# A piece step ahead of the gate's logits, and list work and padding dealt out over several pieces, in a spiking-attention block with a routed feed-forward part

**Profiler page.** How to read it: one execution, slowest core, us unless ns; L and a number is a source line. 1 busy time by engine, 2 the same in 40 slices (tenths; PEclk the granted TensorE clock), 3 DMA queues, 4 the chain that set the end, 5 groups by cost and what they waited for, 6 DMA issues and landing times. The chain is left out here.

```text
span 514.1 us, 9844 instructions
## 1 busy us (share of the span) xinstructions
PE 347.0 (67%) x2634; PEld 292.5 (57%) x2634; DVE 386.9 (75%) x1404; ACT 293.6 (57%) x688; POOL 216.7 (42%) x233
## 2 busy tenths in 40 slices
PE   2585667465775476533578678699999999999100
PEld 2353435233543253222577577699999999999100
DVE  5678897999799879998775857566666666665296
ACT  3457573676474746454473573466666666667083
POOL 3000000055470075553755767755655565555300
PEclk9857776767577556755697899899999999999655
DMA  6901110112121124334212225222222222221399
GB/s 169 298 14 24 23 19 9 25 46 53 34 66 24 17 53 97 89 99 120 77 57 58 69 62 178 67 70 84 79 75 66 78 69 74 64 75 37 112 349 296
DMA packets 62198, 43.37 MB, mean 84 GB/s; under 512 B 29105, under 2 KB 56793, under 8 KB 62144
## 3 DMA queue, kind: packets, MB, share of 16 engines
q1 hardware_dynamic: 53696, 28.85, 21.3%
q0 software_dynamic: 6720, 12.97, 8.1%
q10 hardware_dynamic: 1728, 0.94, 0.6%
HBM read 22.09 MB, written 19.91 MB: 82 GB/s over the span
## 5 line engine op out<-in xcount | busy, mean ns | idle before, releaser
L520 POOL DMA_INDIRECT by_expert<-XG,place x98 | 100.0, 1020 | 184.6 <-DVE place L900 156.9
L505 POOL DMA_INDIRECT by_token<-osp,target x112 | 112.0, 1000 | 79.4 <-issue 79.1
L1379 PE MATMUL PS<-w_now,hid 128*128 128x128 f32 x896 | 110.9, 278 | 0.0
L1379 PEld LDWEIGHTS PS<-w_now,hid 128*128 128x128 f32 x896 | 107.0, 195 | 0.0
L627 ACT ACTIVATE hid<-PS,b1c 128x256 f32<-128x256 f32 x224 | 89.3, 476 | 26.3 <-PE PS L1368 22.3
L1366 PE MATMUL PS<-rows_high,w_high 128*128 128x256 f32 x224 | 70.5, 315 | 7.0 <-DVE rows_low L1001 3.4
L636 ACT ACTIVATE w_now<-W_s 128x512 f32 x56 | 35.4, 632 | 57.4 <-PE PS L1379 56.0
L1367 PE MATMUL PS<-rows_low,w_high 128*128 128x256 f32 x224 | 65.6, 293 | 0.0
L1368 PE MATMUL PS<-rows_high,w_low 128*128 128x256 f32 x224 | 65.5, 292 | 0.0
L1017 DVE TENSOR_TENSOR osp<-PS,b2b 128x256 f32<-128x256 f32 x56 | 23.7, 423 | 49.4 <-PE PS L1379 49.4
L1236 PE MATMUL PS<-xT,wT 128*128 128x392 f32 x96 | 59.5, 748 | 0.7 <-ACT xT L572 0.7
(11 more groups left out here) (178 smaller groups left out, 567.7 us busy)
## 6 DMA issues: line engine op xcount, KB each, us to landing
rows_in<-by_expert SPq DMA_DIRECT2D x56, 130.0 KB, 2.1
X<-in_x SPq DMA_DIRECT2D x7, 448.0 KB, 6.2
out<-X SPq DMA_DIRECT2D x7, 448.0 KB, 6.0
xT<-by_token SPq DMA_DIRECT2D x3, 896.0 KB, 7.4
xT<-in_L_ffn_W SPq DMA_DIRECT2D x4, 512.0 KB
by_token<-osp,target POOLq DMA_INDIRECT x112
H_all<-by_token SPq DMA_DIRECT2D x2, 896.0 KB, 11.8
W_s<-by_token SPq DMA_DIRECT2D x2, 896.0 KB, 11.8
```

The costliest lines, as they stand in the source:

```text
L505: pool.indirect_dma_start(by_token, bass.IndirectOffsetOnAxis(ap=target[b][:, a:a + 1], axis=0), rows_out[b][:, a, :], None, bounds_check= ...
L520: pool.indirect_dma_start(by_expert, bass.IndirectOffsetOnAxis(ap=place[g % SENDING][:, k, r:r + 1], axis=0), XG[g % SENDING][:, r, :], No ...
L1379: m = pe.matmul(PS[:, down_bank(j), a * 128:a * 128 + 128], hid[b % 2][:, hb, a * 128:a * 128 + 128], w2_now[b % 2][:, hb * C:hb * C + C], ...
```

**Old kernel.**

| what | value |
|---|---|
| median of 3 runs | 519.68 us (519.07 to 522.14) |
| the profiled execution | 515.99 us |
| its span, first to last instruction | 514.1 us |
| mean granted TensorE clock | 0.791 |
| busy: TensorE, VectorE, ScalarE, GpSimd | 67%, 75%, 57%, 42% of the span |

**Task.**

```
x = x + conv(layernorm(x))        # q, k, v, y, out: linear maps, each followed by a spiking
                                  # unit that carries a state over the 4 time steps
t = x;  n = layernorm(t)
gate = softmax(n @ Wg)            # 8 experts
topv, topi = top_k(gate, 2);  topv /= sum(topv) + 1e-6
scores = 0, but topv at topi
for e in 8 experts:
    out += (gelu(n @ W1[e] + b1[e]) @ W2[e] + b2[e]) * scores[:, e]     # 128 -> 512 -> 128
result = t + out
```

**Patch.** On TensorE, in the slots after the last block (17 to 19), the first of the slot's steps is issued behind `turn_out` and ahead of `logits`; it stood behind `logits`. On GpSimd a slot's finished steps would also be sent where the slot has no group to scatter. SP's four padding DMAs come one at a time behind fetches 14 to 17, and ScalarE's five behind pieces 10 to 14. On VectorE the counts, the rows done early, the later pieces' counts, their experts and their starts come one each behind steps 10 to 14, and the two products for the gate's weights behind step 31.

```diff
--- before.py
+++ after.py
@@ -81,7 +81,7 @@
     EARLY = -(-(2 * 128 * GATE_CUTS[EARLY_GATES] - E * (ROWS - 1)) // ROWS)
     B1_SLOT = 4
     W1_FROM = 11
-    PAD_AT = 15
+    PAD_AT = 14
 
     STEP_AT = {(16, 20): 0, (17, 9): 1, (17, 15): 2, (17, 21): 3, (18, 9): 4, (18, 15): 5, (18, 21): 6,
                (19, 9): 7, (19, 15): 8, (19, 21): 9}
@@ -427,16 +427,15 @@
             for j in range(DEEP):
                 fetch(j)
             reshape_y(BLOCKS - 1)
-            for j in range(DEEP, PAD_AT):
+            for j in range(DEEP, EARLY):
                 fetch(j)
-            sp.wait_ge(region_ready, 1)
-            pad_src = pad_rows[:]
-            for e in range(E // 2):
-                end = sp.value_load(region_end[0:1, e:e + 1], min_val=e * CAP, max_val=e * CAP + TOK)
-                sp.dma_start(by_expert[bass.ds(end, ROWS), :].rearrange("(p a) c -> p a c", a=HALVES),
-                             pad_src).then_inc(padded, 16)
-            for j in range(PAD_AT, EARLY):
-                fetch(j)
+                if j == PAD_AT:
+                    sp.wait_ge(region_ready, 1)
+                if 0 <= j - PAD_AT < E // 2:
+                    e = j - PAD_AT
+                    end = sp.value_load(region_end[0:1, e:e + 1], min_val=e * CAP, max_val=e * CAP + TOK)
+                    sp.dma_start(by_expert[bass.ds(end, ROWS), :].rearrange("(p a) c -> p a c", a=HALVES),
+                                 pad_rows[:]).then_inc(padded, 16)
             sp.wait_ge(pieces_ready, 2)
             sp.wait_ge(padded, 16 * (E + 1))
             scattered_until(GATES)
@@ -521,11 +520,14 @@
                             ap=place[g % SENDING][:, k, r:r + 1], axis=0), XG[g % SENDING][:, r, :], None).then_inc(scattered[g % SENDING], 16)
 
             for slot in range(-1, END):
+
+                finished = [k - 1 for k in steps_in(slot - 1)[-1:] + steps_in(slot)[:-1] if k]
                 for g in gate_group(slot, 1):
-
-                    steps_now = [k - 1 for k in steps_in(slot - 1)[-1:] + steps_in(slot)[:-1] if k]
                     n = GATED[g][1] - GATED[g][0]
-                    scatter(g, {j: 1 + i * (n - 1) // len(steps_now) for i, j in enumerate(steps_now)})
+                    scatter(g, {j: 1 + i * (n - 1) // len(finished) for i, j in enumerate(finished)})
+                if not gate_group(slot, 1):
+                    for j in finished:
+                        send(j)
             for j in range(max(STEP_AT.values()), PIECES):
                 send(j)
 
@@ -680,10 +682,12 @@
                 piece_on_act(j)
                 if j == PAD_AT - DEEP:
                     act.wait_ge(region_ready, 1)
-                    for e in range(E // 2, E):
-                        end = act.value_load(region_end[0:1, e:e + 1], min_val=e * CAP, max_val=e * CAP + TOK)
-                        act.dma_start(by_expert[bass.ds(end, ROWS), :].rearrange("(p a) c -> p a c", a=HALVES),
-                                      pad_rows[:]).then_inc(padded, 16)
+                if 0 <= j - PAD_AT + DEEP < E // 2:
+                    e = E // 2 + j - PAD_AT + DEEP
+                    end = act.value_load(region_end[0:1, e:e + 1], min_val=e * CAP, max_val=e * CAP + TOK)
+                    act.dma_start(by_expert[bass.ds(end, ROWS), :].rearrange("(p a) c -> p a c", a=HALVES),
+                                  pad_rows[:]).then_inc(padded, 16)
+                elif j - PAD_AT + DEEP == E // 2:
                     act.dma_start(by_expert[E * CAP:E * CAP + ROWS, :].rearrange("(p a) c -> p a c", a=HALVES),
                                   pad_rows[:]).then_inc(padded, 16)
             gate_exponents()
@@ -1085,12 +1089,11 @@
                 do(v.tensor_copy(done256[:, 0:1], early_upto[:, 0:1]))
                 chain(v.tensor_tensor(done256[:, 1:E], early_upto[:, 1:E], early_upto[:, 0:E - 1], ALU.subtract))
 
-            def later_pieces():
+            def later_counts():
 
                 do(v.tensor_scalar(count1[:, 2], count1[:, 1], float(ROWS), None, ALU.mult))
                 chain(v.scalar_tensor_tensor(count1[:, 4], done256[:, 0:E], -1.0 / ROWS, count1[:, 1], ALU.mult, ALU.add))
                 add_up(count1[:, 4], count1[:, 0])
-                find_experts(EARLY, PIECES, count1[:, 0])
 
             def later_starts():
 
@@ -1172,18 +1175,22 @@
             v.sem_inc(region_ready, 1)
 
 
-            step = max(STEP_AT.values())
-            piece_step(step + 1)
-            count_pieces(0)
-            early_rows()
-            piece_step(step + 2)
-            later_pieces()
-            piece_step(step + 3)
-            later_starts()
-            v.tensor_tensor(below[:], below[:], bc(ln[:, 1, 5, :]), ALU.mult).then_inc(gate_scaled, 1)
-            v.tensor_tensor(below2[:, 0], below2[:, 0], ln[:, 1, 5, :], ALU.mult).then_inc(gate_scaled, 1)
-            for k in range(step + 4, PIECES - AHEAD + 1):
+            first = max(STEP_AT.values()) + 1
+            for k in range(first, PIECES - AHEAD + 1):
                 piece_step(k)
+                if k == first:
+                    count_pieces(0)
+                elif k == first + 1:
+                    early_rows()
+                elif k == first + 2:
+                    later_counts()
+                elif k == first + 3:
+                    find_experts(EARLY, PIECES, count1[:, 0])
+                elif k == first + 4:
+                    later_starts()
+                elif k == EARLY + AHEAD:
+                    v.tensor_tensor(below[:], below[:], bc(ln[:, 1, 5, :]), ALU.mult).then_inc(gate_scaled, 1)
+                    v.tensor_tensor(below2[:, 0], below2[:, 0], ln[:, 1, 5, :], ALU.mult).then_inc(gate_scaled, 1)
             for j in range(PIECES - AHEAD, PIECES):
                 add_b2(j, j % DEEP)
 
@@ -1408,6 +1415,10 @@
                     ring_item(it)
                 if 1 <= slot <= BLOCKS:
                     key_value(slot - 1)
+                late_steps = steps_in(slot)
+                if slot > BLOCKS:
+                    for k in late_steps[:1]:
+                        piece_products(k)
                 for g in range(G):
                     if slot == share1_slot[g]:
                         logits1(g)
@@ -1421,8 +1432,7 @@
                     ring_item(it)
                 if 1 <= slot <= BLOCKS:
                     query(slot - 1)
-                late_steps = steps_in(slot)
-                for k in late_steps[:-1]:
+                for k in late_steps[1:-1]:
                     piece_products(k)
                 for it in ring[slot][1]:
                     ring_item(it)
```

**Forecast.** Bound: late TensorE steps idle VectorE, then GpSimd, whose backlog delays `target` of piece 13. 8.1 us (release) minus 2.0 (dealt list) is 6.1: 515.99 becomes 509.9, plus 3.7 to the median gives 513.6, range 509 to 517.5.

**Effect.** New time over old: 0.9845, so faster.

The changed kernel took 511.53 us (median of 4 runs, 509.81 to 513.54) against 520.68 for the kernel before (519.07 to 522.14, 4 runs): a ratio of 0.9845, 95% interval 0.9803 to 0.9886. In a second set, with more runs, it was 511.02 (510.71 to 511.57) against 519.06 (516.7 to 521.65): 0.9836, 0.9813 to 0.986, 8.0 us between the medians. Forecast were 513.6, in a range of 509 to 517.5. The two profiled executions differ by 6.2 us of span (514.1 and 507.9); forecast for that were 6.1.

What follows compares the result with a forecast made beforehand.

Steps and rivals of the forecast that it cites:

- TensorE's first step: TensorE, slots 17 to 19: one step ahead of the logits brings VectorE out of slot 19 9.91 us earlier.
- The choice of the full clock: TensorE, slots 17 to 19: steps taken at 3.44 us; low clock throughout would give VectorE 7.7 us, not 9.91.
- GpSimd is the narrow place: GpSimd's backlog of scatters and sends shifts by 8.1 us, less than VectorE's 9.9; VectorE idles at targets 12 and 13.
- Release: VectorE's `target` of piece 13, let go by a GpSimd send: from 326.80 to 318.7 us, 8.1 earlier.
- One sign: GpSimd's pauses in slots 17 to 19 would be below 1 us if the forecast was right.
- The longer DMAs: GpSimd DMAs starting during VectorE's two-input subtraction take longer; new timing could give +0.9 to -0.7 us, taken as 0.
- The dealt list: VectorE's later-piece list, dealt out behind the release, delays `up` 16: cost 1.0 to 2.0 us, taken as 2.0.
- The sum: Whole kernel: 6.1 us earlier, 509.9 profiled; 3.7 from profiled to median 519.68 carried over, giving 513.6.
- Padding: SP's and ScalarE's pad DMAs, spread one per piece: priced at 0, since GpSimd ends last.
- Rival (a): The release does not end last; VectorE's whole 9.9 us arrives: 509.8, to 508.5. Chance 0.15.
- (b): TensorE's first step no earlier in one or two slots; GpSimd shifts by 4 to 5: 516 to 517. Chance 0.2.
- (c): Slower: GpSimd is set by each group's places, the release does not move, list costs remain: 520.7 to 521.7. Chance 0.08.

Runs made afterwards that it cites:

- e7: The kernel before with only TensorE's first step moved ahead of the logits, in slots 17 and 18 only; 510.29 us, 0.9817 of the kernel before.
- e4: The changed kernel with GpSimd's sends of pieces 8 and 9 ahead of its last six scatters, which follow one by one behind sends 9 to 14; 504.22 us, 0.9682.
- e8: e4 with TensorE's logits put back ahead of the first step; 514.15 us, 0.9873 of the kernel before.
- e1: The kernel before with only TensorE's first step of slots 17 to 19 ahead of the logits, list and padding as they were; 511.46 us, 0.9828.
- Traces 3 and 4: Third and fourth profiled executions of the kernel before, nothing changed; 519.75 and 520.27 us.
- e6: e4 with ScalarE's five pads issued at once behind piece 11, as in the kernel before; 506.11 us, 0.9743 of the kernel before.
- e2: The changed kernel with TensorE's order put back to logits first, list and padding still dealt out; 520.36 us, 1.0000 of the kernel before.
- e5: e4 with sends 8 and 9 ahead of all eight last-group scatters and VectorE's list in nine parts behind steps 10 to 18; 501.64 us, 0.9656.

**Why the prediction was right, and where it was off.**

- **TensorE's first step.** 9.91 us for VectorE were forecast at the full clock; `add_b2` came at 256.55, 272.69, 287.86, ahead of the earlier trace rows by 2.8, 6.9 and 10.1. The logits cost nothing: no `choose` waited for them. Its first operation in slots 17, 18 and 19 of the changed kernel has no bracket:

```profile
257.33 0.18 DVE L838 TENSOR_REDUCE gate<-PS 128x3 f32<-128x24 f32 x1
...
273.46 0.18 DVE L838 TENSOR_REDUCE gate<-PS 128x3 f32<-128x24 f32 x1
...
288.46 0.19 DVE L838 TENSOR_REDUCE gate<-PS 128x4 f32<-128x32 f32 x1
```

  The choice of the full clock held in slots 18 and 19. In slot 17 the first trace still has 0.50 to 0.56 up to 254 us, from the low clock of slot 16, and VectorE yet had nothing to wait for. The Trainium skill (TensorE: Matmul & The Clock Gate, HAM oscillation) describes a wait that throttles the array, so that the next burst starts cold. The traces agree: without the pause of 2.2 to 2.3 us ahead of the logits the clock stayed at 1.00 in slots 18 and 19, where the traces of the kernel before show 0.50 to 0.58. e7, with its logits first in slot 19 only, has 0.52 there (286.5 to 290 us). The changed kernel:

```profile
267.30:271.30 4.00, 3.96 (x44) 3.97 (x44) 3.50 (x22) 2.83 (x5) 1.92 (x2) 1.00 0.25 71
283.00:287.00 4.00, 4.00 (x48) 4.00 (x46) 3.28 (x18) 2.85 (x5) 3.08 (x4) 1.00 0.31 87
```

- **GpSimd is the narrow place.** Release forecast at 318.7, measured 318.62; the wait of 6 us at `target` 13 was 6.96, the 3 at `target` 12 was 1.96. One sign did not come: two of GpSimd's pauses stayed above 1 us (1.76 and 1.69). They lie ahead of the solid backlog, and send 0 and the places still came within 0.3 us of their forecast times. e4 shows that it is the order of the queue, e8 that somewhat more of VectorE's gain arrives once that order is mended (10.4 of 11.7 us), e7 that the third slot hardly counts while it is not.
- **The longer DMAs.** Two in the backlog after (1.33 and 1.16 us against 0.96), some 0.6 us where 0.9 were before: the term of 0 held. The reading behind it was too narrow. Of the four longer ones before, only that of the earlier trace rows began inside the subtraction of the weights; three began inside their cast (line 985). In the fourteen traces, 255 to 345 us, all 118 DMAs above 1.08 us (of 839) began inside that cast (42 of the 115 that began there) or inside a VectorE operation that reads two tiles in SBUF, mostly that subtraction (59 of 97). None of the 176 that began inside `rows_high`, `rows_low` or `add_b2`, which read PSUM, was that long.
- **The dealt list, 2.0 us.** This term was mis-sized. From release to `target` 16 the two traces of the changed kernel have 13.8 and 14.4 where the first of the kernel before has 12.0, so against that trace the 2.0 came out. But 1.0 to 1.6 of it is the cold start, and e1 (13.35) and the kernel before at its median (13.55) pay it as well. Dealing the list out costs 0.3 to 1 us: 13.8 and 14.4 against these with the cold start, e4's 12.80 against 12.00 without.
- **The sum.** 6.1 from trace to trace is what came (267.2 to 261.05, means of two). The timed differences were 9.2 and 8.0 us. Traces 3 and 4 of the kernel before, at its median, are 2.5 us longer than the first two: 1.0 to 1.3 ahead of the release (slot 19 at the low clock), 1.5 behind it; from them to the changed kernel are 8.6. The step that was off is the one that carried 519.68 over as if the 3.7 us between median and trace would stay: they were in part what the change removes. The traced execution itself came as forecast (509.9 and 509.81 us); the 2.1 us between the forecast 513.6 and 511.53 are this step.
- **Padding** at 0: right here, and e6 shows that the cover was needed.
- **Rival (a)** can't be told from the forecast by time: 511.53 lies between its 509.8 and 513.6. It falls by the waits for sends, (b) by the three `add_b2` without a wait, (c) by the release, which came 8.2 us earlier.

What stays open: e2's cost by time (0 within 1.4 us) is less than its one trace says. And what decides whether TensorE starts cold behind the release: its pause ahead of `up` 14 was 2.65 us in trace 3 of the kernel before and in e7, and the clock behind it 0.57 and 1.00.

**What to carry to other kernels.**

A reordering that frees one engine arrives only as far as the next queue in line has room: follow the release back engine by engine, and price the gain at the narrowest (here GpSimd's 8.3 of VectorE's 10). Side work was free ahead of the release and cost about 2.2 us behind it, so deal it out by what ends last and not by step count. When the next queue is bound by its order and not by its work, put first what is waited for: e4's order was worth nearly as much again as the change, and e5 is the version to keep (501.6 us).

**What the hardware showed that I had not expected.**

The time of one and the same kernel hangs on when TensorE gets its clock back behind a pause. In slot 19 of the kernel before the clock was 0.52 for 6 us in one execution and back at 1.00 three microseconds earlier in another, with the same work ahead of it; with the same behind the release that is 2.5 us between executions. Whether the change also narrows the spread of runs is not shown: the changed kernel spread over 0.9 us in one set (6 runs) and over 3.7 in the other (4 runs), the kernel before over 5 (17 runs) and 3.1 (4 runs).

And a DMA whose address comes from a register is no small thing on a compute engine's queue: in e6 four pads held ScalarE 3.92 us, 0.98 each with the load of the register, where the fifth, at a fixed address, took 0.45.
